# q and k as a 12-bit high part and an exact rest: scores as three fp32r matmuls, and looks and a weight conversion in another place

### What is the reference?

```python
# attention, one batch element per core
q = (x @ Wq).reshape(B, S, HEADS, HEAD_DIM).transpose(0, 2, 1, 3)
c_kv = x @ Wkv_down
k = (c_kv @ Wk_up)...; v = (c_kv @ Wv_up)...
q_rope = _apply_rope(q_rope, cos, sin); k_rope = _apply_rope(k_rope, cos, sin)
scores = jnp.einsum('bhqd,bhkd->bhqk', qf, kf) * scale
scores = jnp.where(causal, -jnp.inf, scores)
weights = jax.nn.softmax(scores, axis=-1)
out = jnp.einsum('bhqk,bhkd->bhqd', weights, v)
x = _layernorm(x + out)
# feed-forward, weights are integers 0..31 as int32
Wg = (gate_w - 128.0) * gate_scale[:, None]      # Wu, Wd in the same way
h = jax.nn.silu(x @ Wg.T) * (x @ Wu.T)
x = _layernorm(x + h @ Wd.T)
```

### Which lines change?

q and k of each group of heads are held as `high_t` (rounded to fp32r when written) and `low_t` (the difference from the full value, also fp32r); `less_t` becomes fp32r as well. Each fp32 matmul of `scores` and `scores_t` becomes three fp32r matmuls: high with high, low with high, high with low. For groups 0 and 1 ScalarE writes the high part from PSUM and VectorE subtracts; for groups 2 and 3 ScalarE copies the full values to SBUF and GpSimd rounds and subtracts. ScalarE's looks are fewer and larger (1024 elements) and stand elsewhere in its order, two looks go to VectorE between its moves of the output, and GpSimd converts down_w after its eight masks.

```diff
 LARGEST = 4000.0
-SEEN = ((0, 0, 1024), (0, 1024, 1024), (1, 0, 512), (1, 512, 512), (1, 1024, 512), (1, 1536, 512),
-        (2, 0, 512), (2, 512, 512), (2, 1024, 512), (2, 1536, 512))
+SEEN = ((0, 0, 1024), (0, 1024, 1024), (1, 0, 1024), (1, 1024, 1024), (2, 0, 1024), (2, 1024, 512), (2, 1536, 512))
 LAG = 6
...
         swp = [sb(f"swp{a}", [P, TT, HEADS, ROPE]) for a in range(2)]
         stack = [sb(f"stack{a}", [P, TT, HEADS, LANES]) for a in range(2)]
-        stack_t = [sb(f"stack_t{a}", [P, GROUPS, S]) for a in range(2)]
-        less_t = sb("less_t", [P, GROUPS, S])
+        high_t, low_t = ([sb(f"{part}_t{a}", [P, GROUPS, S], F32R) for a in range(2)] for part in ("high", "low"))
+        full_t = [sb(f"full_t{a}", [P, 2, S]) for a in range(2)]
+        less_t = sb("less_t", [P, GROUPS, S], F32R)
         v_aug = sb("v_aug", [P, TT, HEADS, VW])
...
                         add_swapped(a, t, slice(half * HALF, (half + 1) * HALF)).then_inc(done[half], 1)
+            for a, moved, high_done, low_done in ((0, q_moved, q_high, q_low), (1, k_moved, k_high, k_low)):
+                pool.wait_ge(moved, 1)
+                pool.tensor_copy(high_t[a][:, 2:4, :], full_t[a][:]).then_inc(high_done, 1)
+                pool.wait_ge(high_done, 3)
+                pool.tensor_tensor(low_t[a][:, 2:4, :], full_t[a][:], high_t[a][:, 2:4, :].bitcast(F32), ALU.subtract)\
+                    .then_inc(low_done, 1)
+
             def mask(u):
...
                 for half in range(2):
                     to_high(w, half)
-            mask(0)
-            to_high(2, 0)
-            mask(1)
-            to_high(2, 1)
-            for u in range(2, UNITS):
+            for u in range(UNITS):
                 mask(u)
+            for half in range(2):
+                to_high(2, half)
...
             act.activation(c_sb[:], ps_c, ACT.Copy).then_inc(c_ready, 1)
-            def move_q(half):
-
-                act.wait_ge(q_turned[half], 1)
-                act.activation(stack_t[0][:, 2 * half:2 * half + 2, :], ps_turned_q, ACT.Copy)\
-                    .then_inc(q_moved[half], 1)
+            def high_q(groups):
+
+                act.wait_ge(q_turned[groups.start // 2], 1)
+                act.activation(high_t[0][:, groups, :], ps_turned_q[:, groups.start % 2:groups.start % 2 + groups.stop - groups.start, :],
+                               ACT.Copy).then_inc(q_high, 1)
...
                                    bias=largest[:], accum_out=over[:, n:n + 1]).then_inc(seen, 1)
-            move_q(0)
-            for g in range(2):
-                act.wait_ge(k_turned[0], g + 1)
-                act.activation(stack_t[1][:, g, :], ps_turned_k[g], ACT.Copy).then_inc(k_moved[0], 1)
-            act.wait_ge(largest_set, 1)
-            look(0, 1)
-            move_q(1)
+            high_q(slice(0, 1))
+            act.wait_ge(k_turned[0], 1)
+            act.activation(high_t[1][:, 0, :], ps_turned_k[0], ACT.Copy).then_inc(k_high, 1)
+            act.wait_ge(q_low, 1)
+            high_q(slice(1, 2))
+            act.wait_ge(k_turned[0], 2)
+            act.activation(high_t[1][:, 1, :], ps_turned_k[1], ACT.Copy).then_inc(k_high, 1)
+            act.wait_ge(q_turned[1], 1)
+            act.activation(full_t[0][:], ps_turned_q, ACT.Copy).then_inc(q_moved, 1)
             act.wait_ge(k_turned[1], 2)
-            act.activation(stack_t[1][:, 2:4, :], back[1][:, 0, :].rearrange("p (g t) -> p g t", g=2), ACT.Copy)\
-                .then_inc(k_moved[1], 1)
-            look(1, 2)
+            act.activation(full_t[1][:], back[1][:, 0, :].rearrange("p (g t) -> p g t", g=2), ACT.Copy)\
+                .then_inc(k_moved, 1)
             move_less(0)
             act.wait_ge(v_done, TT)
             act.activation(v_aug[:, :, :, 0:HD], heads_of(ps_v), ACT.Copy).then_inc(v_ready, 1)
-            look(2, 3)
+            act.wait_ge(largest_set, 1)
+            look(0, 1)
             exponential(0)
-            look(3, 4)
             move_less(1)
             exponential(1)
             exponential(2)
-            look(4, 5)
+            look(1, 2)
             move_less(2)
-            exponential(3)
-            exponential(4)
-            exponential(5)
-            look(5, 6)
-            exponential(6)
-            exponential(7)
-            look(6, 8)
+            for u in range(3, UNITS):
+                exponential(u)
+            look(2, 3)
             act.wait_ge(pv_done, GROUPS)
             act.activation(o_sb[:, 3, :], ps_o[3], ACT.Copy).then_inc(o_ready[3], 1)
-            look(8, len(SEEN))
+            look(3, 5)
...
                     rotate(a, half)
+            def low_q(g):
+
+                dve.wait_ge(q_high, g + 1)
+                dve.tensor_tensor(low_t[0][:, g, :], ps_turned_q[:, g, :], high_t[0][:, g, :].bitcast(F32), ALU.subtract)\
+                   .then_inc(q_low, 1)
+
+            def low_k(g):
+
+                dve.wait_ge(k_high, g + 1)
+                dve.tensor_tensor(low_t[1][:, g, :], ps_turned_k[g], high_t[1][:, g, :].bitcast(F32), ALU.subtract)\
+                   .then_inc(k_low, 1)
+
+            for g in range(2):
+                low_q(g)
+                low_k(g)
+
             def maxima(u):
...
                 dve.bn_stats(stat[:, t, pair, :], res[:, t, pair * P:(pair + 1) * P]).then_inc(ln_stat, 1)
+            def look(n):
+
+                w, at, size = SEEN[n]
+                dve.wait_ge(ld_w[w], 16)
+                dve.tensor_scalar(low[w][:, at:at + size], raw[:, w, at:at + size].bitcast(U32), LARGEST, 0.0,
+                                  ALU.is_gt, ALU.add, accum_out=over[:, n:n + 1]).then_inc(seen, 1)
+
             for u in range(UNITS):
...
             move_output(0)
+            look(5)
             move_output(1)
+            look(6)
...
                 if half == 1:
-                    pe.wait_ge(q_moved[0], 1)
+                    pe.wait_ge(q_low, 2)
                 pe.wait_ge(q_rotated[half], TT)
...
                 if half == 1:
-                    pe.wait_ge(k_moved[0], 2)
+                    pe.wait_ge(k_low, 2)
                 pe.wait_ge(k_rotated[half], TT)
...
                 g = u // UH
-                if u == 0:
-                    pe.wait_ge(q_moved[0], 1)
-                    pe.wait_ge(k_moved[0], 1)
-                elif u == UH:
-                    pe.wait_ge(k_moved[0], 2)
-                elif u == 2 * UH:
-                    pe.wait_ge(q_moved[1], 1)
-                    pe.wait_ge(k_moved[1], 1)
+                if u % UH == 0:
+                    pe.wait_ge(q_low, min(g, 2) + 1)
+                    pe.wait_ge(k_low, min(g, 2) + 1)
                 heads = range(UH * u, UH * (u + 1))
-                for h in heads:
-                    q, k, ps = stack_t[0][rows_of(h), g, :], stack_t[1][rows_of(h), g, :], front[u % 2][:, h % UH, :]
-                    pe.matmul(ps[:, 0:P], q[:, 0:P], k[:, 0:P], start=False, stop=True, skip_group_check=True)
-                for h in heads:
-                    q, k, ps = stack_t[0][rows_of(h), g, :], stack_t[1][rows_of(h), g, :], front[u % 2][:, h % UH, :]
-                    op = pe.matmul(ps[:, P:TCOL], q[:, P:S], k, start=False, stop=True, skip_group_check=True)
+                for q_part, k_part in ((high_t, high_t), (low_t, high_t), (high_t, low_t)):
+                    for h in heads:
+                        q, k, ps = q_part[0][rows_of(h), g, :], k_part[1][rows_of(h), g, :], front[u % 2][:, h % UH, :]
+                        pe.matmul(ps[:, 0:P], q[:, 0:P], k[:, 0:P], start=False, stop=q_part is high_t and k_part is low_t,
+                                  skip_group_check=True)
+                for q_part, k_part in ((high_t, high_t), (low_t, high_t), (high_t, low_t)):
+                    for h in heads:
+                        q, k, ps = q_part[0][rows_of(h), g, :], k_part[1][rows_of(h), g, :], front[u % 2][:, h % UH, :]
+                        op = pe.matmul(ps[:, P:TCOL], q[:, P:S], k, start=False, stop=q_part is high_t and k_part is low_t,
+                                       skip_group_check=True)
                 op.then_inc(s_done, 1)
...
                     pe.wait_ge(exp_done, UH * g - 1)
                 else:
-                    pe.wait_ge(q_moved[1], 1)
+                    pe.wait_ge(q_moved, 1)
                 for t in range(TT):
...
                     pe.wait_ge(exp_done, u - 1)
                 elif u == 1:
-                    pe.wait_ge(k_moved[1], 1)
+                    pe.wait_ge(k_moved, 1)
                     pe.wait_ge(v_ready, 1)
                 heads = range(UH * u, UH * (u + 1))
-                for h in heads:
-                    q, k, ps = less_t[rows_of(h), g, :], stack_t[1][rows_of(h), g, :], back[u % 2][:, h % UH, :]
-                    pe.matmul(ps[:, 0:S], k[:, 0:P], q, start=True, stop=False, skip_group_check=True)
-                for h in heads:
```

(18 more changed lines are left out.)

### What did one profiled run look like?

One profiled execution on the slowest core, in us unless ns is written; L12 is line 12 of the kernel. 1 busy time (PEld: TensorE's weight loads), 2 busy tenths in 40 slices (PEclk: granted clock), 3 DMA queues, 4 the chain that ended last, 5 costly groups with the idle time before them and its releaser, 6 DMA issues.

```text
span 51.7 us, 1076 instructions; the slowest of 8 cores (50.8 to 51.7 us)
## 1 busy us (share of the span) xinstructions
PE 44.4 (86%) x398; PEld 32.2 (62%) x398; DVE 29.9 (58%) x85; ACT 30.8 (60%) x66; POOL 16.4 (32%) x34
## 2 busy tenths in 40 slices
PE   2997999999999999998999899599999999991000
PEld 1332789777677777795744354148999999990000
DVE  1880007923962786664514988451588885559930
ACT  0270020088996997979689799352678866950400
POOL 5800001999609579956518000500000000000000
PEclk9999999999999999999999999999999999999995
DMA  0299359998998960000000000000000000000032
GB/s 0 52 292 176 111 25 266 301 367 275 335 327 287 363 198 11 0 0 0 0 13 0 0 6 0 0 0 0 0 19 0 0 0 0 0 13 0 0 102 101
DMA packets 3766, 4.71 MB, mean 91 GB/s; under 512 B 752, under 2 KB 3184, under 8 KB 3760
## 3 DMA queue, kind: packets, MB, share of 16 engines
q1 hardware_dynamic: 3200, 4.23, 28.0%
q10 hardware_dynamic: 560, 0.39, 3.2%
HBM read 4.36 MB, written 0.26 MB: 89 GB/s over the span
## 4 chain that ended last, share of the span: by engine, by line
PE 62%; issue 9%; DVE 8%; DMA 8%; ACT 5%; POOLq 1%; POOL 1%
PE back L747 16%; DMA wd_sb<-wkv_down 8%; PE first L758 7%; PE first L611 5%; PE first L614 5%; ACT pex L274 5%; PE first L595 4%; PE first L544 3%; PE back L536 3%; PE back L625 3%; PE back L641 3%; PE back L644 2%; PE back L693 2%; DVE z L507 2%; PE first L659 1%
## 5 line engine op out<-in xcount | busy, mean ns | idle before, releaser
L287 ACT ACTIVATE w_low<-raw,largest 128x512 fp32r<-128x512 uint32 (+1 forms) x10 | 8.0, 804 | 0.2 <-DMA raw<-gate_w 0.2
L274 ACT ACTIVATE pex<-back 128x768 f32<-128x768 f32 x8 | 6.3, 808 | 1.4 <-PE back L644 1.4
L222 POOL TENSOR_SCALAR w_high<-raw 128x1024 fp32r<-128x1024 int32 x6 | 6.2, 1044 | 1.9 <-DMA raw<-up_w 1.6
L747 PE MATMUL back<-x1t_high,w_high 128*128 128x256 f32 x32 | 6.5, 286 | 0.0
L747 PE MATMUL back<-x1t_low,w_high 128*128 128x256 f32 x32 | 6.6, 286 | 0.0
L391 DVE TENSOR_REDUCE stack<-first 128x2 f32<-128x256 f32 x8 | 3.4, 425 | 5.0 <-PE first L614 5.0
L241 POOL TENSOR_SCALAR_AFFINE_SELECT pex<-pex 128x512 f32<-128x512 f32 x8 | 5.1, 635 | 3.5 <-ACT pex L274 3.5
L343 ACT ACTIVATE sg<-back,gs_sb 128x256 f32<-128x256 f32 x8 | 3.8, 476 | 3.1 <-PE back L747 3.1
L478 DVE SCALAR_TENSOR_TENSOR hf<-back,us_sb,sg 128x256 f32<-128x256 f32 x8 | 3.9, 485 | 2.9 <-ACT sg L343 2.2
L393 DVE TENSOR_REDUCE stack<-first 128x2 f32<-128x512 f32 x8 | 5.4, 681 | 0.0
L747 PEld LDWEIGHTS back<-x1t_high,w_high 128*128 128x128 f32 x32 | 5.0, 192 | 0.5 <-ACT x1t_high L332 0.5
(11 more groups left out here) (92 smaller groups left out, 86.1 us busy)
## 6 DMA issues: line engine op xcount, KB each, us to landing
raw<-gate_w SPq DMA_DIRECT2D x1, 1024.0 KB, 7.1
raw<-up_w SPq DMA_DIRECT2D x1, 1024.0 KB, 10.3
raw<-down_w SPq DMA_DIRECT2D x1, 1024.0 KB, 13.4
xt_sb<-x_t SPq DMA_DIRECT2D x1, 256.0 KB, 3.8
wq_sb<-wq ACTq DMA_DIRECT2D x2, 128.0 KB, 4.4
res<-x_tok SPq DMA_DIRECT2D x1, 256.0 KB, 13.6
out<-z SPq DMA_DIRECT2D x2, 128.0 KB, 1.8
wd_sb<-wkv_down ACTq DMA_DIRECT2D x1, 128.0 KB, 4.0
```

The costliest lines, as they stand in the source:

```text
L222: pool.tensor_scalar(high[w][:, cols], raw[:, w, cols], -ZERO_POINT, 1.0, ALU.add, ALU.mult)\
L274: act.activation(pex[u][:, :, 0:TCOL], back[u % 2][:, :, 0:TCOL], ACT.Exp, scale=SCORE_SCALE).then_inc(exp_done, 1)
L287: act.activation(low[w][:, at:at + size], raw[:, w, at:at + size].bitcast(U32), ACT.Relu, bias=largest[:], accum_out=over[:, n:n + 1]).the ...
L747: op = pe.matmul(ps[f % 2], w[wp][:, k, f * P:(f + 1) * P], x1t[xp][:, k, :], start=(m == 0), stop=(m == len(todo) - 1))
```

### How fast was the old version?

| what | value |
|---|---|
| median of 3 runs | 53.73 us (53.53 to 53.79) |
| the profiled execution | 53.46 us, its span 51.7 us on the slowest core |
| PE busy | 44.4 us (86%) |
| PEld busy | 32.2 us (62%) |
| ScalarE (ACT) busy | 30.8 us (60%) |
| VectorE (DVE) busy | 29.9 us (58%) |
| GpSimd (POOL) busy | 16.4 us (32%) |
| chain that ended last | PE 62%, issue 9%, DVE 8%, DMA 8%, ACT 5% |
| mean granted TensorE clock by core | 0.973 to 0.989 |

### What did the forecast say?

TensorE was taken to bound the stretch of the change, idle only about 0.2 us between 9.8 and 26 us. The sum was 53.7 - 0.6 (scores) + 0.9 (new waits) = 54.0 us, range 52.2 to 57.2.

### Faster or slower?

The kernel now needs 5.5% more time.

The changed kernel takes 56.7 us (two executions, 56.44 and 56.99 us) where the kernel before takes 53.7 us: a ratio of 1.055, with a 95% interval of 1.047 to 1.064. It is 3 us slower.

A forecast was written before the change was run, and what follows sets the result against it.

The forecast's parts named there:

- slow case: Scores: fp32r matmuls of 128 columns run at fp32's four passes, a slot grows 0.45 us, about 57 us; no separate chance.
- a head's six fp32r matmuls: Scores in one strip: three of 256 columns and three of 128, about 0.81 us instead of 0.88.
- Four strips side by side: Scores: four heads run side by side, so one strip's stream is costed; nine slots give back about 0.6 us.
- The low parts ahead of the first scores: Before the first scores: first high and low parts add a ScalarE and a VectorE step, about 0.1 us.
- The wait of `scores(4)` for GpSimd's splitting: At scores(4): GpSimd finishes splitting groups 2 and 3 at 17 to 17.6, costing 0.2 us.
- The looks: On ScalarE: first look delays the first exponential and turn_less(1), about 0.3 us; second, ahead of less_t, costs 0.2 us.
- The 0.1 us ahead of the turn of the normalised x: Before x1t: looks pushed behind the exponentials use up ScalarE's slack, costing 0.1 us.
- The slow rival: Scores: 128-column fp32r at four passes lengthens a slot by 0.45 us, time about 57 us; no separate chance.
- The fast rival: Scores: fp32r loads in a strip hide, slot 0.5 us, ending near 52.3 us; faster overall given 0.36.

### Why the prediction came out as it did

The forecast was 54.0 us, slower at 0.48, within 52.2 to 57.2 us; the kernel takes 56.7 us. The side was right and the range held, but the steps that should have made the loss small failed, and the range reached as far as 57.2 only because of a slow case that did not happen. So the range held by luck.

The main cause of the loss is the split of the scores into fp32r parts. With fp32 scores put back, and only the looks and the conversion of down_w moved, the kernel took 54.8 us: 1.9 us of the 3 us go with the split. It makes twelve matmul instructions of a unit's eight; these make the second unit of a slot late (1.0 us over the kernel) and bring one more instruction fetch, beside the last store (0.8 us). Point by point:

- **The split bought nothing inside a strip.** The prediction took a head's six fp32r matmuls for 0.81 us against 0.88, on the ground that each stream is lengthened by 0.055 us of a weight load that does not hide. In the trace the loads of one strip follow each other every 0.11 us and run beside the streams; that is longer than a one-pass stream of 128 columns (0.06 us) and as long as one of 256. Before, four loads hid behind two streams of 0.11 and two of 0.22 us, about 0.65 us in all, and now six loads make 0.66 us themselves. A unit without another beside it took 0.85 us on most cores before and 0.88 us after. That the loads set the pace is read from these rows; no run varied it.
- **Four strips side by side** was the step that failed worst. The prediction costed one strip and took the others to run beside it. They did while a unit had eight matmul instructions; with twelve, the second unit of a slot (a unit of `scores` and one of `scores_t` side by side) starts 0.29 us behind the first instead of 0.03, and the slot takes 1.12 us instead of 0.88. This costs 0.20, 0.24, 0.24 and 0.31 us at four places, 1.0 us in all; in the two slots behind a `turn_less` it costs nothing, as the second unit waited as long before, for less_t. With the units issued alternately the lag is gone (0.01 us, slot 0.88 us), and the stretch from first scores to last `weigh` is 18.16 us instead of 18.85. That is 0.7 us and not 1.0, as less_t then comes 0.25 us late behind ScalarE's second look. It also ends the idea of a fixed issue rate, 48 ns an instruction.
- **The low parts ahead of the first scores** were put at 0.1 us and cost 0.4: a copy of 0.39 us on ScalarE and two subtractions of 0.42 us on VectorE stand in a row, where before there were two copies on ScalarE that TensorE's masks covered. No run took this part out. The wait of `scores(4)` for GpSimd's splitting was put at 0.2 us; the unit starts 0.36 us later behind its masks than before, and with alternate issue 0.34 us.
- **The looks.** Put at 0.3 and 0.2 us, they measured 0.3 and 0.3 with the moves alone, in fp32. In the changed kernel they cost nothing in the stretch of the scores: the exponential behind the first look ends 0.6 us before TensorE needs it, as the wait for GpSimd and the late units have held TensorE up already. With the units issued alternately the first still costs nothing and the second 0.25 us. The prediction added these waits up, and they overlap. The 0.1 us ahead of the turn of the normalised x did not show: the stretch from the variance to the feed-forward is 2.70 us in both kernels.
- **Left out: down_w's conversion.** Nothing was charged for it, as GpSimd has time there. It runs beside two VectorE additions of two SBUF operands and makes them 1.25 us instead of 0.48; with the conversion moved ahead of the last two masks they take 0.48 us again and the stretch is 0.5 us shorter, 56.1 us in all. The Trainium skill, "GPSIMD Engine Reference", section "Key points", says that the two engines share SBUF interfaces and contend where VectorE has two SBUF inputs; the multiplication just ahead of the additions, with an operand in PSUM, kept its 0.49 us, which agrees.
- **Left out: the instructions themselves.** 64 more matmuls bring a fifth 16 KB fetch that falls on the last store, whose issue grows from 0.34 to 0.9 us or more: 0.75 us. The kernel before with 62 more keep-warm matmuls, whose results nobody uses, shows the same fetch, the same slow issue and the same 2.9 us from the last tile to the end. The Trainium skill, "Runtime: NRT & Kernel Launch", section "Instruction fetch mechanics", has the instruction memory refilled in blocks of 16 KiB over a DMA queue; the trace's five packets of 16 KB agree.
- **The slow rival**, 57 us by four passes for fp32r with 128 columns, came near the number by a mechanism that is not there: two such matmuls start 0.06 us apart in one strip.
- **The fast rival**, loads that hide, is half true: they hide, but come every 0.11 us, twice what it had.

The sum as read from the traces: 0.4 (low parts) + 1.0 (second unit late) + 0.4 (wait for GpSimd's splitting) + 0.5 (conversion beside VectorE) + 0.8 (fetch beside the store) = 3.1 us, against a measured 3.0. The terms depend on one another: each says what its place has grown by, not what its removal would give back. The moves by themselves, with fp32 scores, cost 1.2 us, of which the looks make 0.6; in the changed kernel that 0.6 is covered by the two terms of the split beside it.

What stays open: how many instructions TensorE looks ahead. Both traces fit a reach of six to eight matmuls past the oldest that has not started; no run measured it. Nor was it settled why the store waits for the fetch. That it does is plain: on all 48 cores with a fifth fetch (six kernels) the second store's issue starts during the fetch, takes 0.48 to 1.67 us and ends 0.36 to 0.39 us behind the end of the fetch; on the 16 cores with four fetches it takes 0.34 us.

### What carries over to other kernels?

Fewer passes per product gained nothing here, where each pass brought its own weight load: count the loads in a strip (one every 0.11 us) beside its columns, and take the larger. Price a slot of several units as a whole, not one strip of it, and do not add waits that fall on the same stretch of time. When small matmuls are to run in separate row strips, put matmuls of different strips next to one another in the program; the longer run for one strip pair left the others idle for 0.29 us here. Before a conversion is moved to an idle GpSimd, look at what VectorE does at that moment with two SBUF operands, and after adding instructions look at the last store and the instruction queue.

### What did the runs show of the hardware?

- TensorE starts a matmul of another row strip ahead of matmuls that precede it in the program: in the changed kernel the first of `scores_t(2)` at 20.44 us, before the 256-column ones of `scores(5)` at 20.50; in the kernel before, the first of `scores_t` 0.02 us behind the first of `scores`, with six earlier instructions still to come.
- With the units issued alternately and nothing else changed, core 0 was granted 0.57 of the clock between 36 and 40 us, that is mostly 1.2 GHz where it had 2.4, at the start of the feed-forward, and its feed-forward took 1.5 us longer. Ahead of it TensorE had waited 1.22 us for the normalisation. With five more keep-warm matmuls in that wait it was 0.13 us, and the grant was 1.00 in the same window on all eight cores. With fp32 scores and the same wait of 1.22 us all eight cores kept the full clock as well, so the wait alone does not decide it.
- GpSimd subtracts 512 fp32 elements from SBUF in 1.27 us, and rounds 512 in 0.61.
- A store's issue on SyncE that starts while a 16 KB block of instructions is being fetched ends 0.36 to 0.39 us behind the fetch, on 48 of 48 cores; without a fetch it takes 0.34 us.
